# The projection's bias moved from TensorE to VectorE, which takes the product from four PSUM banks

## The chip, the core and the metric

The kernel runs on one core of a Trainium2 chip. A core has five engines with instruction queues of their own: TensorE (PE; its weight loads are PEld), VectorE (DVE), ScalarE (ACT), GpSimd (POOL) and SyncE (SP), which here issues most of the DMAs. They meet through semaphores. The metric is the device time of one execution in microseconds (us).

## What is computed

Four graph layers run over 6250 nodes, 256 channels and 100000 edges. The part that matters here is the end of each of the two attention layers of the first one:

```python
def _gat_layer(x, src, dst, ..., Wo, bo, b, lg, lb):
    ...
    out = jax.ops.segment_sum(msg, dst, num_segments=N).reshape(N, D)
    out = out @ Wo + bo + b
    mu = out.mean(-1, keepdims=True)
    var = out.var(-1, keepdims=True)
    out = (out - mu) / jnp.sqrt(var + EPS_LN) * lg + lb
    return out + x

def _bn_relu(x, g, bvec, relu=True):
    mu = x.mean(0)
    var = x.var(0)
    x = (x - mu) / jnp.sqrt(var + EPS_BN) * g + bvec
    return jnp.maximum(x, 0.0) if relu else x
```

D is 256, in 8 heads of 32 channels. Everything is float32.

## The kernel before

The program is a row of stages, each a block with a barrier at its end. `phase_project_norm` runs twice, as layer 1 and layer 2. It takes what attention left, the message sums of the nodes (`agg`), the rows carried over tile borders (`cagg`) and the self loops' rows (`x`, loaded from a table), each with a factor for a head (`fac`), and makes of them the projected, normalised rows and the channel sums for the batch norm.

The nodes lie in NT = 50 tiles of 128 partitions; CT = 5 tiles are a chunk, and there are NCK = 10 chunks. Each engine runs its own loop over chunks c and tiles n, written out by hand; that order is the whole schedule. For a chunk:

- **Weighing** (`weigh`, VectorE, four passes of 128x1280): `agg` times its factor (L1290), `x` times its factor (L1292), their sum (L1294), and the carried rows added (L1295). The carried rows are weighed by GpSimd (`carried_rows`, L1259) into `s2`, which has one buffer, so that it can start on a chunk only when the sum before it is made (`sum_ready`).
- **Turning**: TensorE transposes a tile (`turn`, L1353, two transposes) and ScalarE copies the result to SBUF (`copy_turned`, L1395).
- **Projecting** (`project`): a matmul of a row of ones with the bias row (L1362, one row of the array), and two matmuls with `Wo` (L1364), into one of two banks `psO`. ScalarE copies the product into `agg` (`keep`, L1399).
- **Statistics** (`stats`, VectorE, L1300 to L1305), of a chunk when its five keeps are done; ScalarE takes the root (`deviation`, L1414); VectorE makes factor and shift of it (`factors`, L1310 and L1311); ScalarE normalises tile by tile (`normalise`, L1404).
- **Finish** (VectorE, two passes of 128x1280): times `lg` (L1317), plus h (L1319). h is loaded by SyncE (`load_h`, which waits for the finish two chunks earlier, `y_ready`) and has `lb` added by GpSimd (`shift_h`, L1263).
- **Sums**: ScalarE squares a tile (`square`, L1410), and TensorE adds its rows and squares over the nodes by two matmuls (`sums`, L1370 and L1371).

In float32 every matmul shows as two records. TensorE turns tile n+1, projects tile n and sums tile n-20. ScalarE copies the turned tile n+1, keeps n, normalises n-10 and squares n-15, and takes the root of chunk c-1 at the end of chunk c. VectorE's loop is: factors(c-2), finish(c-3), stats(c-1), weigh(c+1). GpSimd does `carried_rows(c)` and then `shift_h(c-3)`.

## Time and profile before

| | |
|---|---|
| median of 3 runs | 8141.57 us (8141.2 to 8141.99) |
| the profiled execution | 8135.34 us |
| its span, first to last instruction | 8133.7 us |
| PE, PEld busy | 5761.5 us, 3891.1 us |
| DVE, ACT, POOL busy | 4586.6 us, 2378.3 us, 4573.6 us |
| stage in layer 1 | 1659 to 1866 us of the span |
| stage in layer 2 | 3150 to 3358 us of the span |

The span is from the first to the last instruction of one profiled execution; the time of the same execution lies a little above it, and the median of the other runs above that. A timeline row gives start, duration, engine, line, operation and tiles (written one first), a count where instructions are merged, and in brackets the idle time ahead of it with what ended it. "PEclk" is TensorE's granted clock, as a share of the full one.

### The profile page before, as it was taken

What the parts mean: (1) busy time and instruction counts of PE and PEld (TensorE: products, weight loads), DVE (VectorE), ACT (ScalarE), POOL (GpSimd) and SP (SyncE); (2) the same over time, 40 slices, a digit from 0 to 9 for tenths busy, and PEclk for the clock granted to TensorE, in tenths of its full rate; (3) what the DMA queues carried; (4) which work ended last, traced back from release to release, by engine and by line L of the source; (5) the groups of instructions that cost most, each with busy time, mean ns of one, the idle gap of its engine ahead of it and who ended that gap; (6) DMA issues with size and microseconds to landing.
All of it is one profiled execution on the core that took longest, in us unless ns stands there. A gap on an engine that the chain in (4) does not pass through costs nothing. (4 is left out here: it accounts for less than half of the span.)

```text
span 8133.7 us, 110772 instructions
## 1 busy us (share of the span) xinstructions
PE 5761.5 (71%) x22914; PEld 3891.1 (48%) x23071; DVE 4586.6 (56%) x9419; ACT 2378.3 (29%) x7407; POOL 4573.6 (56%) x4130
## 2 busy tenths in 40 slices
PE   3489888787888986667777899555565766666640
PEld 2155555455555553566666444444444434344320
DVE  4457777765777776744444322444447444444438
ACT  0256666434666661300000111000002222222212
POOL 0057777423777761157777000777761888888870
PEclk7589999878999996755555799777777888888875
DMA  1355554224554441211111233555542666666664
GB/s 41 88 165 136 135 136 135 78 62 141 136 136 135 134 119 48 87 43 31 31 31 31 89 119 118 134 131 131 131 121 73 67 69 68 68 68 68 68 91 162
DMA packets 547119, 784.12 MB, mean 96 GB/s; under 512 B 92084, under 2 KB 422917, under 8 KB 545566
## 3 DMA queue, kind: packets, MB, share of 16 engines
q0 software_dynamic: 265920, 476.22, 30.5%
q1 hardware_dynamic: 279662, 304.81, 12.3%
q14 instruction: 148, 1.21, 0.1%
q10 hardware_dynamic: 1348, 1.21, 0.0%
q8 instruction: 41, 0.67, 0.0%
HBM read 531.97 MB, written 249.93 MB: 96 GB/s over the span
## 5 line engine op out<-in xcount | busy, mean ns | idle before, releaser
L649 POOL DMA_INDIRECT at_x<-table,at_idx x1664 | 1590.2, 956 | 1112.4 <-ACT at_idx L762 569.7
L2465 POOL DMA_INDIRECT acc<-sc_rows,sc_idx x832 | 1358.7, 1633 | 298.4 <-DMA acc<-sc_rows,sc_idx 183.0
L1874 POOL DMA_INDIRECT gated<-rel_table,rel_idx x784 | 741.2, 945 | 845.2 <-ACT rel_idx L1920 606.6
L724 PE MATMUL at_psO<-at_x,at_main 128*128 128x273 f32 x3328 | 1002.7, 424 | 182.4 <-DVE agg L914 181.9
L1721 POOL DMA_INDIRECT conv_x<-conv_table,conv_idx x784 | 753.5, 961 | 393.3 <-issue 238.6
L2505 PE MATMUL sc_psR<-gated,sc_pick 128*128 x1664 | 601.2, 457 | 454.7 <-ACTq L2543 450.8
L1902 PE MATMUL rel_psO<-gated,rel_hot 128*128 x1664 | 596.4, 535 | 436.5 <-issue 220.8
L724 PEld LDWEIGHTS at_psO<-at_x,at_main 128*128 128x128 f32 x3328 | 578.0, 193 | 561.3 <-issue 452.4
L914 DVE TENSOR_TENSOR agg<-agg,at_psO 128x273 f32 x1664 | 724.9, 436 | 206.6 <-DVE agg L914 174.6
L1902 PEld LDWEIGHTS rel_psO<-gated,rel_hot 128*128 128x128 f32 x1664 | 455.2, 281 | 578.1 <-issue 480.2
L2505 PEld LDWEIGHTS sc_psR<-gated,sc_pick 128*128 128x128 f32 x1664 | 298.6, 212 | 747.6 <-issue 739.4
L2541 ACT COPY sc_rows<-sc_psR 128x257 f32<-128x257 f32 x832 | 310.5, 373 | 1121.1 <-POOLq L2464 1090.4
L810 ACT COPY at_row<-at_psO 1x273 f32<-1x273 f32 x1664 | 523.3, 373 | 323.0 <-PE at_psO L724 322.2
L1949 DVE TENSOR_TENSOR rel_sums<-rel_sums,rel_psO 128x256 f32 x832 | 349.7, 420 | 433.0 <-PE rel_psO L1902 330.6
L1758 PE MATMUL conv_psO<-conv_msg,conv_hot 128*128 x1664 | 381.9, 421 | 296.0 <-DVE conv_msg L1809 263.2
L905 DVE TENSOR_TENSOR at_x<-at_x,at_psE 128x512 f32<-128x512 f32 x832 | 560.6, 674 | 0.8 <-issue 0.8
L1758 PEld LDWEIGHTS conv_psO<-conv_msg,conv_hot 128*128 128x128 f32 x1664 | 362.8, 331 | 315.0 <-issue 315.0
L2608 DVE SCALAR_TENSOR_TENSOR sc_idxf<-sc_count,sc_delta 128x8 f32<-128x8 f32 x105 | 17.6, 167 | 722.3 <-POOLq L2464 721.9
L702 PE MATMUL at_psA<-a_ij,at_fullT 128*128 x3328 | 402.5, 256 | 0.0
L702 PEld LDWEIGHTS at_psA<-a_ij,at_fullT 128*128 128x128 f32 x3328 | 395.0, 195 | 0.0
L1745 PE MATMUL conv_psF<-w_radial,conv_attr 12*128 12x64 f32 x1568 | 359.5, 420 | 17.3 <-DMA conv_attr<-in_attr_T 17.3
L2107 PE MATMUL cr_psO<-cr_wr,cr_hT 128*128 128x512 f32 x800 | 371.6, 600 | 0.0
(425 smaller groups left out, 9282.9 us busy)
## 6 DMA issues: line engine op xcount, KB each, us to landing
at_place<-places SPq DMA_DIRECT2D x208, 256.0 KB, 3.7
rel_table<-cr_rows SPq DMA_DIRECT2D x50, 1024.0 KB, 4.4
at_x<-table,at_idx POOLq DMA_INDIRECT x1664
acc<-zeros SPq DMA_DIRECT2D x204, 128.5 KB
la_t<-acc SPq DMA_DIRECT2D x40, 642.5 KB, 6.6
acc<-sc_rows,sc_idx POOLq DMA_INDIRECT x832, 3.9
pj_x<-table SPq DMA_DIRECT2D x20, 640.0 KB, 4.2
conv_x<-conv_table,conv_idx POOLq DMA_INDIRECT x784, 2.4
```

Of the source, the lines that this page charges most:

```text
L649: pool.indirect_dma_start(x[b][:, j, 0:TABW], None, d.table[0:NR, :], bass.IndirectOffsetOnAxis(ap=idx[b][:, j:j + 1], axis=0)).then_inc(x ...
L702: nc.tensor.matmul(psA[:, j, :], fullT[:, j, :], m.a_ij[:, bass.ds(ns[j] * (2 * H) + H, H)], start=False, stop=False, skip_group_check=True)
L724: ins = nc.tensor.matmul(psO[j % BANKS][:, 0:AGG], main[b % 2][:, j, :], x[b][:, j, 0:AGG], start=True, stop=True)
L810: nc.scalar.copy(row0[b % 2][:, j, :], psO[j % BANKS][0:1, 0:AGG]).then_inc(copied, 1)
L905: nc.vector.tensor_tensor(v, v, psE[:, j:j + 2, :].unsqueeze(3).to_broadcast([P, 2, H, C]), ALU.mult).then_inc(rhs_ready, 1)
L914: nc.vector.tensor_tensor(to, to, psO[j % BANKS][:, 0:AGG], ALU.add).then_inc(acc_done, 1)
L1721: pool.indirect_dma_start(x[b][:, j, :], None, d.conv_table[:, :], bass.IndirectOffsetOnAxis(ap=idx[b][:, j:j + 1], axis=0)).then_inc(x_re ...
L1758: ins = nc.tensor.matmul(psO[b][j // (GROUP // 2)][:, j % (GROUP // 2), :], hot[b][:, j, :], msg[:, bass.ds(ts[j] * K, K)], start=True, st ...
L1874: pool.indirect_dma_start(x[:, at:at + D], None, d.rel_table[:, :], bass.IndirectOffsetOnAxis(ap=idx[r][:, j:j + 1], axis=0)).then_inc(x_r ...
L1902: ins = nc.tensor.matmul(psO[q][j % PER // (PER // 2)][:, j % (PER // 2), :], hot[b][:, j, :], x[:, bass.ds(ts[j] * D, D)], start=True, st ...
L2465: pool.indirect_dma_start(d.acc[k][0:NR + P, :], bass.IndirectOffsetOnAxis(ap=idx[b][:, j:j + 1], axis=0), rows[b % 2][:, j, :], None, com ...
L2505: nc.tensor.matmul(psR[j % 4][:, 0:K], pick[b % 2][:, j, :], m.gated[:, bass.ds(ns[j] * K, K)], start=True, stop=True).then_inc(r_ready, 1)
```

## The change

The bias rows `bo` and `b` are loaded to all 128 partitions instead of one, and VectorE adds them to each other. The matmul of the bias leaves `project`. `keep` moves from ScalarE to VectorE: it adds the bias row to the product and writes the sum into `agg`. `psO` has four banks instead of two. VectorE's keeps of chunk c are put as follows: one ahead of weigh(c+1), two between its second and third pass, one behind it, and one behind the finish, which itself goes behind the weighing; the statistics go ahead of it. The squares are taken a chunk later (n-20) and the sums too (n-25).

```diff
-        bias = sb("bias", [1, 2, D])
+        bias = sb("bias", [P, 2, D])
...
-        psO = [ps(f"psO{b}", [P, D]) for b in range(2)]
+        psO = [ps(f"psO{b}", [P, D]) for b in range(BANKS)]
...
-                sp.dma_start(bias[:, 0, :], w[f"bo{l}"].rearrange("(o n) -> o n", o=1)).then_inc(w_ready, 16)
-                sp.dma_start(bias[:, 1, :], w[f"b{l}"].rearrange("(o n) -> o n", o=1)).then_inc(w_ready, 16)
+                sp.dma_start(bias[:, 0, :], w[f"bo{l}"].rearrange("(o n) -> o n", o=1).to_broadcast([P, D])).then_inc(w_ready, 16)
+                sp.dma_start(bias[:, 1, :], w[f"b{l}"].rearrange("(o n) -> o n", o=1).to_broadcast([P, D])).then_inc(w_ready, 16)
...
-                def weigh(c):
+                def keep(n):
+
+                    dve.wait_ge(o_ready, n + 1)
+                    v.tensor_tensor(agg[:, n, 0:D], psO[n % BANKS][:], bias[:, 0, :], ALU.add).then_inc(kept, 1)
+
+                def weigh(c, between=()):
...
                     ch.link(v.tensor_tensor(heads(x[b][:]), heads(x[b][:]), f(c, 2), ALU.mult))
+                    for n in between:
+                        keep(n)
                     dve.wait_ge(carried, c + 1)
...
-                weigh(1)
-                for c in range(1, NCK + 3):
+                for c in range(NCK + 3):
+                    n = c * CT
                     if 0 <= c - 2 < NCK:
                         factors(c - 2)
+                    if 0 <= c - 1 < NCK:
+                        stats(c - 1)
+                    if c < NCK:
+                        keep(n)
+                    if c + 1 < NCK:
+                        weigh(c + 1, (n + 1, n + 2))
+                    elif c < NCK:
+                        keep(n + 1)
+                        keep(n + 2)
+                    if c < NCK:
+                        keep(n + 3)
                     if 0 <= c - 3 < NCK:
                         finish(c - 3)
-                    if c - 1 < NCK:
-                        stats(c - 1)
-                    if c + 1 < NCK:
-                        weigh(c + 1)
+                    if c < NCK:
+                        keep(n + 4)
...
-                    q = n % 2
+                    q = n % BANKS
                     pe.wait_ge(t_copied, n + 1)
 
-                    if n >= 2:
-                        pe.wait_ge(kept, n - 1)
-                    nc.tensor.matmul(psO[q][:], m.ones[0:1, :], bias[0:1, 0, :], start=True, stop=False)
+                    if n >= BANKS:
+                        pe.wait_ge(kept, n - BANKS + 1)
                     for k in range(2):
-                        ins = nc.tensor.matmul(psO[q][:], sT[q][:, k, :], wo[:, k, :], start=False, stop=(k == 1))
+                        ins = nc.tensor.matmul(psO[q][:], sT[n % 2][:, k, :], wo[:, k, :], start=(k == 0), stop=(k == 1))
...
-                        if 0 <= n - 4 * CT < NT:
-                            sums(n - 4 * CT)
+                        if 0 <= n - 5 * CT < NT:
+                            sums(n - 5 * CT)
...
-                def keep(n):
-                    act.wait_ge(o_ready, n + 1)
-                    nc.scalar.copy(agg[:, n, 0:D], psO[n % 2][:]).then_inc(kept, 1)
-
...
-                        if n < NT:
-                            keep(n)
                         if 0 <= n - 2 * CT < NT:
                             normalise(n - 2 * CT)
-                        if 0 <= n - 3 * CT < NT:
-                            square(n - 3 * CT)
+                        if 0 <= n - 4 * CT < NT:
+                            square(n - 4 * CT)
```

VectorE's order in layer 1 at c = 5, from the factors of chunk 3 to the weighing of chunk 6, before:

```order
L1310 RECIPROCAL pj_rs<-pj_rs 128x5
L1311 SCALAR_TENSOR_TENSOR pj_shift<-pj_mv,pj_rs 128x5
L1317 TENSOR_TENSOR agg<-agg,pj_par 128x5x256
L1319 TENSOR_TENSOR agg<-agg,pj_h 128x5x256
L1300 BN_STATS pj_st<-agg 128x6 x5
L1303 BN_AGGR pj_mv<-pj_st 128x2 x5
L1305 TENSOR_SCALAR pj_rs<-pj_mv 128x5
L1290 TENSOR_TENSOR pj_s<-agg,fac 128x1280
L1292 TENSOR_TENSOR pj_x<-pj_x,fac 128x1280
L1294 TENSOR_TENSOR pj_s<-pj_s,pj_x 128x1280
L1295 TENSOR_TENSOR pj_s<-pj_s 128x1280
```

The same place in the changed kernel, from the statistics of chunk 4 to the finish of chunk 2 (one more keep follows; L1287 is the keep, L1295 to L1302 the weighing, L1324 and L1326 the finish):

```order
L1307 BN_STATS pj_st<-agg 128x6 x5
L1310 BN_AGGR pj_mv<-pj_st 128x2 x5
L1312 TENSOR_SCALAR pj_rs<-pj_mv 128x5
L1287 TENSOR_TENSOR agg<-pj_psO,pj_bias 128x256
L1295 TENSOR_TENSOR pj_s<-agg,fac 128x1280
L1297 TENSOR_TENSOR pj_x<-pj_x,fac 128x1280
L1287 TENSOR_TENSOR agg<-pj_psO,pj_bias 128x256 x2
L1301 TENSOR_TENSOR pj_s<-pj_s,pj_x 128x1280
L1302 TENSOR_TENSOR pj_s<-pj_s 128x1280
L1287 TENSOR_TENSOR agg<-pj_psO,pj_bias 128x256
L1324 TENSOR_TENSOR agg<-agg,pj_par 128x5x256
L1326 TENSOR_TENSOR agg<-agg,pj_h 128x5x256
```

The finish has gone behind the weighing, and the keeps stand ahead of it, in its middle and behind it.

TensorE's order in layer 1 where the sums begin, before (L1353 turns, L1362 is the bias, L1364 the product, L1370 and L1371 the sums):

```order
L1353 MATMUL pj_psT<-ident,pj_s 128x128 x2
L1362 MATMUL pj_psO<-pj_bias,ones 128x256
L1364 MATMUL pj_psO<-pj_wo,pj_sT 128x256 x2
L1370 MATMUL pj_psS<-agg,node_mask 128x256
L1371 MATMUL pj_psS<-pj_sq,node_mask 128x256
L1353 MATMUL pj_psT<-ident,pj_s 128x128 x2
```

And in the changed kernel, five tiles later (L1369 turns, L1379 is the product, L1385 and L1386 the sums):

```order
L1369 MATMUL pj_psT<-ident,pj_s 128x128 x2
L1379 MATMUL pj_psO<-pj_wo,pj_sT 128x256 x2
L1385 MATMUL pj_psS<-agg,node_mask 128x256
L1386 MATMUL pj_psS<-pj_sq,node_mask 128x256
L1369 MATMUL pj_psT<-ident,pj_s 128x128 x2
```

A tile has one matmul less, and the sums come in at tile 25 instead of tile 20.

## Rows read from the trace of the kernel before

**Rows 1.** The page: the span, and the instructions in it.
```profile
span 8133.7 us, 110772 instructions
```

**Rows 2.** Timeline, layer 1's stage, both ends: start us, us, engine, line, operation, tiles, count.
```profile
1659.05 2.34 POOL L1259 TENSOR_TENSOR pj_s<-cagg,fac 128x1280 f32<-128x1280 f32 x1 [126.09 <-POOLq L1137]
1659.06 3.67 DVE L1290 TENSOR_TENSOR pj_s<-agg,fac 128x1280 f32<-128x1280 f32 x1 [0.52 <-PEq L1137]
...
1865.78 0.42 DVE L1334 TENSOR_SCALAR pj_s<-pj_psS 128x256 f32<-128x256 f32 x1 [5.13 <-PE pj_psS L1371]
```

**Rows 3.** Timeline of VectorE, layer 2's stage, first and last.
```profile
3150.34 3.67 DVE L1290 TENSOR_TENSOR pj_s<-agg,fac 128x1280 f32<-128x1280 f32 x1 [0.52 <-PEq L1137]
...
3357.72 0.42 DVE L1334 TENSOR_SCALAR pj_s<-pj_psS 128x256 f32<-128x256 f32 x1 [5.12 <-PE pj_psS L1371]
```

**Rows 4.** Busy time by stretch, layer 1: bounds, length, engines, clock, DMA.
```profile
1673.00:1690.00 17.00, 17.00 (x39) 10.10 (x39) 11.11 (x14) 3.02 (x9) 9.38 (x4) 0.50 0.16 48
```

**Rows 5.** Timeline of TensorE, layer 1, one tile early in the stage.
```profile
1694.04 1.22 PE L1362 MATMUL pj_psO<-pj_bias,ones 1*128 1x256 f32 x2
...
1695.19 2.08 PE L1364 MATMUL pj_psO<-pj_wo,pj_sT 128*128 128x256 f32 x4
...
1697.62 1.22 PE L1362 MATMUL pj_psO<-pj_bias,ones 1*128 1x256 f32 x2
```

**Rows 6.** Timeline of TensorE, layer 1, one tile late in the stage.
```profile
1772.34 0.38 PE L1353 MATMUL pj_psT<-ident,pj_s 128*128 128x128 f32 x2
...
1774.24 0.59 PE L1370 MATMUL pj_psS<-agg,node_mask 128*128 128x256 f32 x2
...
1775.11 0.38 PE L1353 MATMUL pj_psT<-ident,pj_s 128*128 128x128 f32 x2
```

**Rows 7.** Timeline of VectorE, layer 1, one chunk and its neighbours.
```profile
1741.57 0.19 DVE L1310 RECIPROCAL pj_rs<-pj_rs 128x5 f32<-128x5 f32 x1 [6.71 <-ACT pj_rs L1414]
...
1744.81 1.73 DVE L1300 BATCH_NORM_STATS2 pj_st<-agg 128x6 f32<-128x256 f32 x5
...
1747.12 1.48 DVE L1290 TENSOR_TENSOR pj_s<-agg,fac 128x1280 f32<-128x1280 f32 x1
...
1751.57 1.49 DVE L1295 TENSOR_TENSOR pj_s<-pj_s 128x1280 f32<-128x1280 f32 x1
1757.23 0.19 DVE L1310 RECIPROCAL pj_rs<-pj_rs 128x5 f32<-128x5 f32 x1 [4.17 <-ACT pj_rs L1414]
...
1761.21 1.73 DVE L1300 BATCH_NORM_STATS2 pj_st<-agg 128x6 f32<-128x256 f32 x5
```

**Rows 8.** Groups by line, layer 1's stage: count | busy us, mean ns | idle.
```profile
L1362 PE MATMUL pj_psO<-pj_bias,ones 1*128 1x256 f32 x100 | 46.8, 557 | 0.2 <-ACT pj_sT L1395 0.2
...
L1404 ACT ACTIVATE agg<-agg,pj_shift,pj_rs 128x256 f32<-128x256 f32 x50 | 30.0, 600 | 0.9 <-DVE pj_shift L1311 0.9
...
L1410 ACT ACTIVATE pj_sq<-agg 128x256 f32<-128x256 f32 x50 | 20.2, 411 | 21.0 <-DVE agg L1319 16.3 <-PE pj_psS L1371 3.6
```

**Rows 9.** The page: groups by line, whole program, same columns.
```profile
L1949 DVE TENSOR_TENSOR rel_sums<-rel_sums,rel_psO 128x256 f32 x832 | 349.7, 420 | 433.0 <-PE rel_psO L1902 330.6
```

**Rows 10.** Timeline of SyncE, GpSimd and VectorE, layer 1, where passes meet.
```profile
1811.64 19.44 SPq L1238 DMA_DIRECT2D pj_h<-in_x  x2
...
1815.98 3.50 POOL L1263 TENSOR_TENSOR pj_h<-pj_h,pj_par 128x1280 f32<-128x1280 f32 x1 [7.43 <-DMA pj_h<-in_x]
1816.77 4.06 DVE L1294 TENSOR_TENSOR pj_s<-pj_s,pj_x 128x1280 f32<-128x1280 f32 x1
1820.87 1.49 DVE L1295 TENSOR_TENSOR pj_s<-pj_s 128x1280 f32<-128x1280 f32 x1
```

**Rows 11.** Timeline of VectorE, layer 1, the last finish.
```profile
1857.63 1.49 DVE L1317 TENSOR_TENSOR agg<-agg,pj_par 128x1280 f32<-128x1280 f32 x1 [3.37 <-ACT agg L1404]
```

**Rows 12.** Busy time by stretch, the stage behind the projection.
```profile
1885.00:1888.80 3.80, 3.69 (x11) 2.52 (x10) 2.84 (x3) 1.54 (x5) 0.00 (x0) 0.50 0.51 172
1888.80:1892.00 3.20, 3.20 (x18) 2.60 (x17) 1.10 (x1) 1.84 (x8) 0.00 (x0) 1.00 0.01 3
```

## What the change is predicted to do

> **What bounds the kernel now.** The change touches one stage, the projection, which runs once in each of two layers. On the page I read the span first, 8133.7 us [rows 1]; the executions that carry it took 8135.34 us, and the median of the plain runs is 8141.57 us, 6.2 us more, which I add at the end. Then VectorE's timeline at the stage's ends: in layer 1 its first pass starts at 1659.06 and the first read of the finished sums at 1865.78, 206.7 us [rows 2]; in layer 2 it is 3150.34 to 3357.72, 207.4 us [rows 3]. So 414 us of the span, 5%, can move. Nothing before or behind overlaps it: a barrier stands on both sides.
>
> Inside the stage the limit changes half way. The table by stretches shows TensorE's granted clock at 0.50 (1.2 GHz) with PE busy all of 17 us [rows 4]; later the same four product records take half the time (the high level, 2.4 GHz) [rows 5, 6]. In the low part TensorE sets the pace: one tile takes 3.58 us, of which 1.15 us from the first bias matmul to the first weight matmul, and 2.43 us for the four product records and the next two transposes [rows 5]. Five tiles are 17.9 us, while VectorE has under 12 us of work. In the late part a tile with the sums takes 2.77 us, the two sums 0.87 us of it [rows 6], 13.9 us a chunk, yet chunks come every 16.4 us (statistics at 1744.81 and 1761.21) [rows 7]. There the loop is serial: VectorE waits for ScalarE's deviation, which stands behind all of ScalarE's copies of the chunk, and TensorE waits for VectorE's weighing. The wait of 4.17 us before L1310 is VectorE's part of that [rows 7].
>
> **The bias on TensorE.** Removed are 50 matmuls a layer of two records each, 46.8 us busy in layer 1 [rows 8]. At the low clock that is 1.15 us a tile, so TensorE's pace falls from 3.58 to 2.43 us, 12.2 us a chunk [rows 5]. At the high clock about half, 0.6 us, goes; a tile with sums is then some 2.15 us, 10.8 us a chunk. Both lie below what VectorE will need, so none of the 46.8 us counts in itself: what counts is what VectorE needs.
>
> **The keeps on VectorE.** Added are 50 additions a layer of 128x256 from PSUM. The nearest row is the same shape and source in a later stage, L1949, 420 ns [rows 9]. With the gap to the next instruction I take 0.45 us; 0.65 us is the upper bound, should each have 0.2 us of wait before it (L1949's 433 us idle are nearly all a wait for TensorE, which tells nothing of a satisfied wait). Five a chunk: 2.25 us, upper 3.25. VectorE's own work in a chunk, read off the free one: factors and finish 3.24 us (1741.57 to 1744.81; two passes of 1.47, so 0.30 for the factors and 2.94 for the finish), statistics 2.31 (to 1747.12), weighing 5.94 (to 1751.57 + 1.49) [rows 7]. Sum 11.49, with the keeps 13.74 us. ScalarE loses 5 x 0.37 us and with it VectorE's wait: the deviation is ready some 2.1 us behind the weighing (an estimate: transpose and copy of one tile, then 0.60 + 0.41 for normalise and square [rows 8] and the root), while VectorE is busy with a keep, a finish and a keep, 3.8 us.
>
> **GpSimd's passes come out of cover.** GpSimd has two passes a chunk on SBUF, 2.34 us (L1259) and 2.88 us (L1263). Now they lie mostly in VectorE's waits. Where they meet one of its passes with two SBUF inputs, one side stands: L1263 asked at 1815.98 in the middle of L1292, took 3.50 us instead of 2.88, and L1294 behind it took 4.06 instead of 1.49, 2.57 us lost; the very first L1290 took 3.67 us beside an L1259 of 2.34 [rows 2, 10], so a pass ends some 1.33 us behind the one it stood for. In the new order VectorE has no wait left to hide them. L1259 starts as a weighing ends; VectorE then does one keep (0.45) and comes to finish, which stands until 2.42 and ends its first pass at about 3.75 instead of 1.94: 1.8 us lost. L1263 needs the h chunk, whose load is issued when a finish ends and lands 4.34 us later (1811.64 to 1815.98) [rows 10]. The finish ends 5.2 us behind the weighing, so L1263 asks at 9.6 us, inside the new first weighing pass: 2.57 us lost. The chunk becomes 13.74 + 1.8 + 2.57 = **18.1 us**, more than the 16.4 of now. That is the price of the change, and the steady part loses by it.
>
> Here stands a rule. No row shows a VectorE instruction with PSUM and one SBUF input beside a GpSimd pass. The Trainium skill, "SBUF — State Buffer" (two physically separate sides), gives the shared port pair as an exclusive lock, taken by a VectorE instruction with two SBUF inputs and held to its end; by it a keep with its one SBUF input never stands. The trace agrees for the passes. If keeps did stand, the sum would barely move, since the finish behind the keep stands for the same pass anyway.
>
> **The chain, layer 1** (a weighing of chunk k ends at T(k); times of the profile).
> T1: the first product ends about 1671.0 (0.56 + 0.6 us behind 1667.8, then 1.87). From there one keep 0.45, weighing 5.94, two keeps 0.9, and GpSimd's three first passes 2.34 + 2 x 2.88 = 8.1 less 1.85 beside keeps and the wait for the first product: 1684.5. Now it is 1681.4, so 3 us are lost here. The two bias rows become 128 KB each, and push the loads behind them back by an estimated 1.2 us; that is within it.
> T1 to T4: after T the last tile's product is there 2.6 us later at the low clock (0.56 + 1.87 + drain); then keep 0.45, factors 0.30, statistics 2.31, keep 0.45, two passes 2.93, two keeps 0.9, two passes 3.0: 12.9 us. If the clock stays low throughout, the keep of the third tile waits 0.6 us more in each. With the mean, T4 = 1684.5 + 39.2 = 1723.7; now 1734.9, chunks of 19.8 us.
> T4 to T9: 5 x 18.1 = 90.5, T9 = 1814.2; now 1822.4 (1820.87 + 1.49) [rows 10].
> The tail: the product of tile 49 at T9 + 14.6 (one tile 2.6, one 3.4, four at 2.15); the finish of chunk 6 has run before its keep, at +16.3. Factors and statistics to +18.9; finish of chunk 7 with an L1263 in it to +24.4; factors of the last chunk +24.7; ScalarE's five normalise and square pairs, 1.01 each [rows 8], to +29.8. The last h was asked for at +24.4, lands at +28.8, its shift ends +31.7, the last finish +34.5. The squares and last sums follow it by 5.1 us as now (1860.65 to 1865.78): +39.6. Now this is 43.4 us, 3.4 of it the last finish waiting for normalise [rows 11], because squares of the chunk before stand in ScalarE's queue; the square put a chunk later takes that away. TensorE's sums from +14.6 on need 5 x 4.3 = 21.7 us, under it. End: 1814.2 + 39.6 = 1853.8, against 1865.8: **12 us less**. I take 11.6, as the last sums may run partly at the low clock.
> Layer 2 has the same rows and the same length: 23.2 us in all. 8135.3 - 23.2 + 6.2 = 8118.3, forecast **8118.5 us**.
>
> **Clock.** In the low part TensorE was busy without a gap and its clock stayed at 0.50; it rose as the sums came in. In the next stage, transposes and products without a one-row matmul took it from 0.50 to 1.00 after some 4 us of work [rows 12]. So I expect it to rise in the bursts of the new kernel early. It matters little while VectorE sets the pace.
>
> **Rivals.**
> Slower: the clock. With VectorE at 18.1 us a chunk TensorE has 7 us idle in each; if the clock then never rises, a tile with sums costs 2.43 + 2 x 0.87 = 4.17 us, 20.9 a chunk, above 18.1 (it decides from 3.62 us a tile). T9 is then T5 + 4 x 20.9 = 1825.4, and behind it come 20.9 and five chunks of sums of 8.7: 1889.8, 24 us a layer more than now, 8189 us. Against it: transposes, products and sums without a one-row matmul are the mix at which the clock rose as the sums came in and, without sums, in [rows 12]. The Trainium skill, "TensorE: Matmul & The Clock Gate" (A second HAM failure mode), warns that cycling through PSUM banks with small idle times makes the clock swing; by that rule this rival is the case. The trace so far bears it out only in short stretches. Chance 0.08.
> Nothing gained: keeps at 0.65 us, 9 us a layer, eat most of the 11.6: 8136. Chance 0.15. Or the bias did not matter, because waits I have not seen (ScalarE's normalise holding back a turned copy) take its place: 8141. Chance 0.07.
> Faster: GpSimd's second pass falls on keeps and statistics, and 2.57 x 5 = 13 us a layer are not lost: 8092. That needs the h load to land before 8.4 us behind the weighing, against 9.6. Chance 0.10.
>
> **Numbers.** Forecast 0.60, its own range 8105 to 8138 (T1 to T4 by 3 us, the tail by 4, the keeps part of the way to 0.65). The range over the cases, 8090 to 8150, leaves out the slower rival and the odd end of others. About 0.2%, 16 us, is what a measurement here can tell from none: under 8125.3 lie 0.48 of my forecast and the faster case, 0.58; above 8157.9 the clock rival and a little, 0.10; between, 0.32.
>
> **What would show it.** Right: VectorE nearly without idle from T4 on, chunks (first weighing pass to the next) of 13 us then 18 us; the first pass of finish at 3.3 us and the second weighing pass at 4 us. The stage 195 us instead of 206.7. Wrong: chunks of 16 us or less late (GpSimd hidden), VectorE waiting for TensorE's products late (the clock), keeps with idle time before each.

## The result, and the profile after

| | before | changed |
|---|---|---|
| median of 5 runs (lowest to highest) | 8141.99 us (8141.2 to 8151.95) | 8109.7 us (8107.34 to 8113.47) |
| ratio | | 0.9953, 95% interval 0.9942 to 0.9964 |
| the profiled execution | 8135.34 us, span 8133.7 | 8113.47 us, span 8111.5 |
| stage in layer 1, layer 2 | 206.7, 207.4 us | 187.8, 187.9 us |

The change takes 32.3 us off the median. The two stages, from the first weighing pass to the first read of the sums, lose 38.4 us together; in this pair of profiles the span lost only 22.2. Half of the 16 us between the two lies in the scatter stage far behind, which the change does not touch: it took 1634.0 us before and 1642.4 in the changed kernel. The rest lies in other stages. The first experiment comes back to that. So from here on the stage is measured in the profile, and the whole in ratios to the kernel before. Each ratio is taken against executions of the kernel before that went with it: their median was 8141.3 us for the first four experiments, 8142.3 for the next four and 8146.3 for the last four.

The answers to [rows 1 to 3]: the page, and VectorE's timeline at both ends of each layer's stage.

```profile
span 8111.5 us, 110370 instructions
...
1659.47 3.68 DVE L1295 TENSOR_TENSOR pj_s<-agg,fac 128x1280 f32<-128x1280 f32 x1 [0.53 <-PEq L1137]
...
1847.26 0.42 DVE L1350 TENSOR_SCALAR pj_s<-pj_psS 128x256 f32<-128x256 f32 x1 [5.69 <-PE pj_psS L1386]
...
3134.37 3.67 DVE L1295 TENSOR_TENSOR pj_s<-agg,fac 128x1280 f32<-128x1280 f32 x1 [0.53 <-PEq L1137]
...
3322.29 0.42 DVE L1350 TENSOR_SCALAR pj_s<-pj_psS 128x256 f32<-128x256 f32 x1 [5.69 <-PE pj_psS L1386]
```

Where in the stage? T(k) is the end of the fourth weighing pass of chunk k, as in the prediction; the pitches are T(k+1) - T(k) in layer 1, us:

| | to T1 | T1 to T4 | T4 to T9, each | tail |
|---|---|---|---|---|
| before | 22.3 | 13.8, 19.7, 19.9 | 18.2, 16.4, 16.4, 17.4, 19.1 | 43.4 |
| changed | 25.6 | 12.2, 12.0, 12.4 | 17.8, 17.8, 17.0, 17.8, 17.8 | 37.5 |

The gain lies between T1 and T4 (53.5 us become 36.6) and in the tail (5.9 less). To T1 3.3 us are lost, and from T4 to T9 it is 88.1 for 87.5: nothing. The table by stretches of the changed kernel, layer 1 (bounds, length, then PE, PEld, DVE, ACT, POOL busy, the granted clock, DMA), beside [rows 4]:

```profile
1673.00:1690.00 17.00, 7.92 (x29) 6.17 (x28) 14.71 (x16) 1.49 (x4) 13.05 (x4) 0.70 0.37 116
1690.00:1705.00 15.00, 11.03 (x47) 8.49 (x45) 13.10 (x30) 6.47 (x14) 2.34 (x1) 0.85 0.15 44
1705.00:1725.00 20.00, 11.73 (x40) 9.31 (x41) 17.61 (x29) 5.86 (x15) 4.68 (x2) 0.75 0.11 33
1725.00:1741.00 16.00, 5.82 (x26) 4.50 (x25) 15.79 (x25) 4.92 (x14) 4.42 (x2) 0.82 0.26 83
```

The last two of these stretches before:

```profile
1705.00:1725.00 20.00, 20.00 (x45) 11.94 (x46) 9.99 (x20) 7.36 (x19) 2.34 (x1) 0.50 0.11 33
1725.00:1741.00 16.00, 16.00 (x38) 9.60 (x37) 9.69 (x17) 6.50 (x18) 5.17 (x2) 0.50 0.29 83
```

Before, TensorE was busy all of the time at 0.50. Now it is busy for 36 to 74% of a stretch at a mean of 0.70 to 0.85. Its timeline shows the first rise, near 1674, and what a tile costs at either level:

```profile
1671.63 1.91 PE L1379 MATMUL pj_psO<-pj_wo,pj_sT 128*128 128x256 f32 x4
...
1673.76 1.20 PE L1379 MATMUL pj_psO<-pj_wo,pj_sT 128*128 128x256 f32 x4
...
1691.60 1.03 PE L1379 MATMUL pj_psO<-pj_wo,pj_sT 128*128 128x256 f32 x4
...
1692.68 1.03 PE L1379 MATMUL pj_psO<-pj_wo,pj_sT 128*128 128x256 f32 x4
```

A product and the next two transposes take 2.13 us at the low clock (1671.63 to 1673.76) and 1.08 at the high one (1691.60 to 1692.68), against 3.58 with the bias before, at the low clock [rows 5].

One late chunk of VectorE, with GpSimd's two passes, beside [rows 7, 10]:

```profile
1721.56 0.42 DVE L1287 TENSOR_TENSOR agg<-pj_psO,pj_bias 128x256 f32<-128x256 f32 x1
...
1721.73 2.34 POOL L1259 TENSOR_TENSOR pj_s<-cagg,fac 128x1280 f32<-128x1280 f32 x1 [10.04 <-DVE pj_s L1302]
1721.90 3.51 DVE L1324 TENSOR_TENSOR agg<-agg,pj_par 128x1280 f32<-128x1280 f32 x1
...
1725.44 1.49 DVE L1326 TENSOR_TENSOR agg<-agg,pj_h 128x1280 f32<-128x1280 f32 x1
...
1730.13 1.48 DVE L1295 TENSOR_TENSOR pj_s<-agg,fac 128x1280 f32<-128x1280 f32 x1
...
1731.44 2.91 POOL L1263 TENSOR_TENSOR pj_h<-pj_h,pj_par 128x1280 f32<-128x1280 f32 x1 [7.37 <-DMA pj_h<-in_x]
1731.53 4.17 DVE L1297 TENSOR_TENSOR pj_x<-pj_x,fac 128x1280 f32<-128x1280 f32 x1
1735.73 0.76 DVE L1287 TENSOR_TENSOR agg<-pj_psO,pj_bias 128x256 f32<-128x256 f32 x2
1736.40 1.48 DVE L1301 TENSOR_TENSOR pj_s<-pj_s,pj_x 128x1280 f32<-128x1280 f32 x1
...
1739.33 0.42 DVE L1287 TENSOR_TENSOR agg<-pj_psO,pj_bias 128x256 f32<-128x256 f32 x1
```

From keep to keep it is 17.77 us, and VectorE has no wait in it. Two passes stand: L1324 takes 3.51 us beside L1259, 2.02 more than L1326 behind it; L1297 takes 4.17 beside L1263, 2.68 more. The other 13.07 us are VectorE's own work. A keep costs 0.34 us from its start to the next instruction's (1721.56 to 1721.90; two in 0.67 at 1735.73). In the one pitch of 17.0 the pass L1263 came later, beside the two keeps, and L1301 stood for it by 1.9 us.

### The profile page after: what moved, and what is told of

It reads as the page before. It is cut to its first block and busy times, and to the rows that moved or that the text cites. A ratio compares the mean times of both kernels' runs of the same rounds, so it can differ in the third digit from the quotient of the medians.

```text
span 8111.5 us, 110370 instructions
## 1 busy us (share of the span) xinstructions
PE 5656.8 (70%) x22714; PEld 3862.9 (48%) x22871; DVE 4664.6 (58%) x9519; ACT 2347.2 (29%) x7307; POOL 4599.1 (57%) x4130
## 5 line engine op out<-in xcount | busy, mean ns | idle before, releaser
L1754 PE MATMUL conv_psF<-w_radial,conv_attr 12*128 12x64 f32 x1568 | 359.5, 419 | 17.5 <-DMA conv_attr<-in_attr_T 17.5
```

## The experiments

Two theories were to be told apart. **Clock**: the gain comes from TensorE's clock, which the one-row matmul of the bias held at the low level; that the keeps went to VectorE brings nothing. **Path**: as in the prediction, the gain comes from the bias's 1.15 us a tile and from what VectorE does meanwhile, and the clock is a side matter. As it turned out, the experiments leave something of both.

### The changed kernel once more

Nothing is edited.

> The changed kernel once more, as the measure for the others. In its profile the projection stage took 187.8 us in layer 1 (206.7 before) and 187.8 + 0.1 or so in layer 2, together 38 us less, but the span only 22 us less and the median of the runs 32 us less. Theory (the rest is scatter between executions of the stages with gathered transfers): the stages come out within 0.5 us of that again, the median lies 28 to 40 us under the kernel before. Rival (something behind the stage really got slower by 6 to 16 us): the scatter stage, 1634.0 us before and 1642.4 us after, is again 5 us or more longer here than in the kernel before.

Measured: 8106.97 us (8100.67 to 8108.87, 5 runs), ratio 0.9955 (0.9941 to 0.9969); stages 188.4 and 187.8 us; the scatter stage of this profile 1638.9 us. The stages come out the same within 0.6 us. The scatter stage is 3.5 us shorter than in the other profile of the same kernel, but still 4.9 longer than in the one profile of before, so this run alone does not refute the rival. The profiles of all runs do: from GpSimd's first to its last instruction in that stage it is 1603.5 to 1618.9 us in the eight profiles with VectorE's keeps and 1610.5 to 1619.4 in the six with ScalarE's. The two medians say 32 and 34 us of gain, and their intervals reach from 25 to 48; a single span is not good to 10 us here.

### The kernel before, without the bias matmul

```diff
-                    nc.tensor.matmul(psO[q][:], m.ones[0:1, :], bias[0:1, 0, :], start=True, stop=False)
...
-                        ins = nc.tensor.matmul(psO[q][:], sT[q][:, k, :], wo[:, k, :], start=False, stop=(k == 1))
+                        ins = nc.tensor.matmul(psO[q][:], sT[q][:, k, :], wo[:, k, :], start=(k == 0), stop=(k == 1))
```

> The kernel before without the bias matmul; the bias is left out of the result, all else as before (keeps on ScalarE, two banks, old order). It tells what TensorE's part gives alone. Theory A (with the matmul gone TensorE's clock rises within the first chunk, and the old serial loop is left): the early chunks fall from 19.8 us to about 14 us (statistics 2.3, weighing 5.9, and some 5 to 6 us until the chunk is kept), the late ones from 16.4 to about 15.5; some 20 us a layer less, 40 in all, about 8102 us, no worse than the changed kernel, which then gains nothing by moving the keeps. Theory B (VectorE's keeps between the passes carry the gain): the early chunks fall only to 17 us, the late ones stay, 8 to 10 us a layer, about 8123 us.

Measured: 8100.32 us, ratio 0.9949 (0.9934 to 0.9964); stages 184.8 and 185.0 us; pitches from T1 to T4 11.2, 11.9, 15.0, late ones 16.4 and a last one of 18.9, tail 39.8. With the keeps on ScalarE, two banks and the old order, taking the bias matmul out brings all that the change brings: 22 us a stage, 3 us more than the change. It does not say yet whether that is the matmul's time or the clock.

### The same bias matmul over all 128 rows

The bias tile has the bias in partition 0 and zeros below, and the ones have all rows, so the sum is the same and the matmuls are as many. The two bias rows are loaded to all partitions, as in the changed kernel.

```diff
...
+                ch.link(v.tensor_tensor(bias[:, 0, :], bias[:, 0, :], bias[:, 1, :], ALU.add))
+                v.tensor_scalar(bias[:, 0, :], bias[:, 0, :], m.is_p0[:, 0:1], None, ALU.mult).then_inc(bias_ready, 1)
...
-                    nc.tensor.matmul(psO[q][:], m.ones[0:1, :], bias[0:1, 0, :], start=True, stop=False)
+                    nc.tensor.matmul(psO[q][:], m.ones[:], bias[:, 0, :], start=True, stop=False)
```

> The kernel before with its bias matmul made one of all 128 rows of the array (ones times a tile whose first row is the bias and whose other rows are zero); same count, same columns, same order. Theory A (it is the one-row form that keeps TensorE's clock at 0.50): the clock rises within a few us of the first product, as in the stage behind; the early chunks fall from 19.8 to about 15 us, the stage is 12 to 17 us shorter in each layer, 8108 to 8118 us. Theory B (the clock stays low for another reason, and only taking TensorE's work away counts): the granted clock stays at 0.50 until the sums, the chunks at 19.8 us, time within 3 us of the kernel before.

Measured: 8106.63 us, ratio 0.9959 (0.9943 to 0.9974); stages 191.1 and 189.1 us. Its table by stretches, same columns:

```profile
1673.00:1690.00 17.00, 10.68 (x39) 8.63 (x39) 10.41 (x4) 3.16 (x9) 11.61 (x4) 0.70 0.51 153
1690.00:1705.00 15.00, 12.31 (x55) 9.97 (x55) 9.98 (x22) 6.31 (x17) 2.34 (x1) 0.88 0.20 63
1705.00:1725.00 20.00, 14.60 (x59) 11.40 (x58) 15.35 (x29) 10.52 (x30) 2.34 (x1) 0.83 0.22 66
1725.00:1741.00 16.00, 12.91 (x56) 10.74 (x56) 11.38 (x20) 6.89 (x20) 5.18 (x2) 0.89 0.30 83
```

No matmul was taken away, and the clock is at 0.70 to 0.89 where it was 0.50; the bias matmul, 1*128 before, shows 34.8 us busy in the stage instead of 46.8, though it does 128 times the multiplications. The pitches from T1 to T4 are 12.0, 12.5, 15.8. What cost the kernel before 35 us a run was that the matmul used one row of the array.

The one-row form costs in two ways, and this run changes both. One tile that still ran at the low clock:

```profile
1700.94 0.64 PE L1354 MATMUL pj_psT<-ident,pj_s 128*128 128x128 f32 x2
1701.37 1.06 PE L1363 MATMUL pj_psO<-pj_bias,ones 128*128 128x256 f32 x2
1702.22 1.89 PE L1365 MATMUL pj_psO<-pj_wo,pj_sT 128*128 128x256 f32 x4
1703.93 0.40 PE L1354 MATMUL pj_psT<-ident,pj_s 128*128 128x128 f32 x2
```

From transposes to transposes it is 2.99 us, against 3.58 with the one-row matmul at the same clock [rows 5]. So 0.59 us a tile, 2.9 a chunk, is the form's own time. The pitch fell from 19.7 to 12.5 us; by this estimate the larger part of it is the clock, and the clock alone was not isolated.

### The changed kernel with a one-row matmul put back

```diff
+                    nc.tensor.matmul(psO[q][:], m.ones[0:1, :], m.zeros[0:1, 0:D], start=True, stop=False)
                     for k in range(2):
-                        ins = nc.tensor.matmul(psO[q][:], sT[n % 2][:, k, :], wo[:, k, :], start=(k == 0), stop=(k == 1))
+                        ins = nc.tensor.matmul(psO[q][:], sT[n % 2][:, k, :], wo[:, k, :], start=False, stop=(k == 1))
```

> The changed kernel with a one-row matmul put back in front of each product (ones times a row of zeros, so that the result is the same). Theory A (one-row matmuls keep the clock low, and TensorE then sets the pace of the early chunks): granted clock 0.50 until the sums come in at tile 25, early chunks 17 to 18 us instead of 12.2, late ones 17.8 as they are; about 17 us a layer more than the changed kernel, about 8143 us, the whole gain gone. Theory B (the clock rises all the same): 1 to 3 us a layer more, 8112 to 8116 us.

Measured: 8158.28 us, ratio 1.0022 (1.0012 to 1.0031): 50 us over the changed kernel and slower than before. Stages 211.7 and 216.9 us.

```profile
1690.00:1705.00 15.00, 15.00 (x34) 9.08 (x34) 8.82 (x19) 1.49 (x4) 0.31 (x1) 0.50 0.10 35
1705.00:1725.00 20.00, 20.00 (x46) 11.53 (x45) 11.67 (x24) 5.68 (x13) 3.32 (x2) 0.50 0.12 33
1725.00:1741.00 16.00, 16.00 (x36) 9.47 (x36) 8.95 (x21) 4.23 (x11) 1.36 (x1) 0.50 0.14 41
1741.00:1760.00 19.00, 19.00 (x43) 10.86 (x42) 15.70 (x25) 5.78 (x15) 5.91 (x2) 0.50 0.23 70
```

TensorE is busy without a gap and the clock stays at 0.50, even one stretch longer than before, since the sums come a chunk later. With this the rest of the change stands alone, and it is a loss. It is also 15 us slower than Theory A said: T1 to T4 takes 54.1 us, as forecast, but T4 to T9 91.2 and 90.6 instead of 88.1, and the tails are 40.0 and 45.5.

This run puts back the matmul's time and its hold on the clock together. Either alone should cost little from T1 to T4: a tile without it takes 2.13 us at the low clock (above), and a tile with it some 1.9 at the high one (an estimate from the late tile of before, 2.77 less 0.87 for the sums [rows 6]), and both leave five tiles below the 12.4 us that VectorE needs. No run puts back one without the other.

The Trainium skill, "TensorE: Matmul & The Clock Gate" (What's actually happening), says that the clock gate goes by how busy the array has been. These rows do not agree with it as it stands: from 1690 to 1760 TensorE is busy for all of 70 us, at 0.50. Why the one-row form is different no run shows.

### The kernel before, with the sums a chunk later

```diff
-                for c in range(NCK + 4):
+                for c in range(NCK + 5):
...
-                        if 0 <= n - 4 * CT < NT:
-                            sums(n - 4 * CT)
+                        if 0 <= n - 5 * CT < NT:
+                            sums(n - 5 * CT)
...
-                        if 0 <= n - 3 * CT < NT:
-                            square(n - 3 * CT)
+                        if 0 <= n - 4 * CT < NT:
+                            square(n - 4 * CT)
```

> The kernel before with one part of the change alone: ScalarE's squares and TensorE's sums one chunk later; the bias product, two banks and ScalarE's keeps stay. Theory A: the tail falls from 43.4 to about 39 us as it did with the bias product over all rows (42.1 to 37.5), but the sums, which are what raises the clock, start a chunk later too, so that one more early chunk runs long (chunk pitches of 18 instead of 13.8 us): -4 and +2 to +4 us in a layer, median 8134 to 8144 us. Rival B: the later sums only shorten the tail, -8 us in two layers, 8130 to 8135 us.

Measured: 8142.67 us, ratio 0.9997 (0.9987 to 1.0006): no change. Stages 207.3 and 204.7 us; the pitch from T5 to T6 is 18.2 us instead of 16.4. TensorE's timeline where the sums begin:

```profile
1758.29 2.08 PE L1364 MATMUL pj_psO<-pj_wo,pj_sT 128*128 128x256 f32 x4
...
1763.73 1.06 PE L1370 MATMUL pj_psS<-agg,node_mask 128*128 128x256 f32 x2
...
1766.02 1.13 PE L1364 MATMUL pj_psO<-pj_wo,pj_sT 128*128 128x256 f32 x4
```

The clock rises in the first tile that has sums. In the kernel before it rose at 1745, with its first sums; a chunk later it is 1764. So the mix of a tile counts: with two sums in the tile the clock rises though the one-row matmul is there, with the one-row matmul, a product and two transposes it did not in 68 us. How soon it rises differs: with the one-row matmul put back into the changed kernel, the sums begin at 1767.25 and the clock rises only at the end of the second tile with sums (the third one's product takes 1.13 us, at 1775.08). The tail fell to 38.3 us in layer 2 but stayed at 43.7 in layer 1, where the clock was 0.62 from 1825 to 1840 us. TensorE had stood idle for 4.91 us before that stretch and then took two tiles with sums at the low level; ahead of the same tile in layer 2 it stood for 1.07 us and stayed at the high one.

### The bias over all rows, and the sums a chunk later

The edits of the last experiment and of the third together.

> The kernel before with the bias matmul over all rows of the array (as in the third run) and with the squares and sums a chunk later, as the change has them. It tells whether the later squares shorten the tail, as predicted (3.4 us a layer: the last finish no longer waits for a normalise that stands behind squares). Theory A: behind the last weighing 38 us instead of 41 to 42, 6 to 7 us in all, about 8100 us. Rival (the finish waits for the h load and its shift anyway): the tail within 1 us, 8105 to 8108 us.

Measured: 8096.3 us, ratio 0.9946 (0.9931 to 0.9962); stages 185.8 and 185.6 us; tails 37.5 and 37.7 us, against 42.1 and 41.1 with the old sums. The last finish, first with the bias over all rows alone, then with the later sums too:

```profile
1845.91 1.49 DVE L1317 TENSOR_TENSOR agg<-agg,pj_par 128x1280 f32<-128x1280 f32 x1 [3.37 <-ACT agg L1405]
```

```profile
1835.43 3.19 DVE L1317 TENSOR_TENSOR agg<-agg,pj_par 128x1280 f32<-128x1280 f32 x1 [0.93 <-ACT agg L1405]
```

The wait for normalise falls from 3.37 to 0.93 us, as the prediction had it. The same kernel also weighs the move of the keeps: here the keeps are ScalarE's, the bias is TensorE's, and the stage is 2 us shorter than in the changed kernel (the ratios, 0.9946 and 0.9953, do not tell the two apart). Moving bias and keeps to VectorE was not needed for the gain.

### Two banks instead of four

```diff
-    BANKS = 4
+    BANKS = 2
```

> The changed kernel with two banks for the product instead of four. Theory A (VectorE comes to each keep later than TensorE has made the product with two banks too, as TensorE needs 1.1 to 2.0 us a tile at the high clock): within 4 us of the changed kernel, 8103 to 8111 us. Theory B (VectorE takes a product only every few passes, so TensorE has to run ahead of it by four): TensorE stands for the bank, the keeps then wait for it, chunks 1 us or more longer and the clock falls more often: 8125 us or more.

Measured: 8098.46 us (8097.48 to 8110.06), ratio 0.9949 (0.9934 to 0.9964); stages 187.6 and 187.3 us, the same as with four (187.8 and 187.9). The intervals overlap, and the stages lie in Theory A's case; the median is below its 8103. TensorE now waits for a keep to free a bank, 18 times and 29.2 us in layer 1, where with four banks it waited for none; but its wait for the weighing falls from 77.2 to 46.0 us, so the wait has only moved. The four banks do nothing. The granted clock with two banks is 0.60, 0.89, 0.74, 0.68 in the four stretches, as uneven as with four; so the swing that the prediction took up from the Trainium skill, "TensorE: Matmul & The Clock Gate" (A second HAM failure mode), is there in small, but the run with half the banks has it too.

### The changed kernel without GpSimd's second pass

lb is one number for each channel, added to all nodes; the batch norm behind subtracts the mean over nodes, so it cancels.

```diff
-                    nc.gpsimd.tensor_tensor(h[c % 2][:], h[c % 2][:], par[:, 1, :].unsqueeze(1).to_broadcast([P, CT, D]), ALU.add).then_inc(shifted, 1)
+                    pool.sem_inc(shifted, 1)
```

> The changed kernel without GpSimd's pass L1263 over the h chunks (lb is left out of the result; loads and semaphores stay). It prices that pass. Theory A (each one makes VectorE stand for the shared way to SBUF, 2.6 to 2.7 us in its second weighing pass): chunks with it fall from 17.8 to 15.1 us, five in each layer, the second chunk (two such passes) from 16.9 to about 12, the tail by 2 to 4: 20 to 22 us a layer, 8062 to 8067 us. Rival (a product or a copy is late just behind it and takes its place): chunks of 17 us, 5 us a layer, about 8097 us.

Measured: 8068.29 us, ratio 0.9904 (0.9889 to 0.9919); stages 168.1 and 168.0 us. Late pitches are 15.1 instead of 17.8: 2.7 us each, the 2.68 that L1297 stood. More than half of a chunk's price in standing (4.70 us) is gone, and nothing took its place. From the start to T4 and in the tail another 4.5 and 2.5 us go.

### The kernel before without it

The same edit in the kernel before.

> The kernel before without GpSimd's second pass (L1263, the addition of a constant for each column, which the normalisation over all rows cancels). Theory A (in the kernel before, VectorE waits 4.17 us a chunk for ScalarE's keeps and TensorE's clock, so passes that stand for L1263 lie mostly inside a wait): a stage becomes 4 to 10 us shorter, median 8120 to 8134 us. Rival B: it brings what it brings in the kernel after, -20 us a stage, median 8100 us or less.

Measured: 8122.14 us, ratio 0.9971 (0.996 to 0.9983); stages 194.5 and 199.1 us, 12 and 8 less. T2 to T5 stand at 36.2, 55.9, 75.8, 94.0 us from the start, to the tenth the times of before: there TensorE set the pace and the pass lay in VectorE's waits. Only the late pitches (in layer 1 15.2 for 16.4 to 19.1) and the tail (39.2 for 43.4) gain. In the changed kernel the same edit is worth 20 us a stage. That is the price of cover: VectorE without a wait pays for every pass of GpSimd's.

### The finish between the keeps and the third weighing pass

```diff
                     for n in between:
                         keep(n)
+                    if done is not None:
+                        finish(done)
                     dve.wait_ge(carried, c + 1)
...
-                        weigh(c + 1, (n + 1, n + 2))
+                        weigh(c + 1, (n + 1, n + 2), c - 3 if c >= 3 else None)
...
```

> The changed kernel with one thing moved: the finish of chunk c-3 stands between the keeps in the middle of the weighing and its third pass, instead of behind the weighing. Behind a weighing VectorE then has keeps, factors and statistics, some 3.7 us and the wait for the fifth product, none of which has two inputs in SBUF but one of 5 elements; GpSimd's two passes, 5.2 us, start there, the h chunk having been asked for some 3 us before the weighing's end. Theory A (the passes are then covered): work 11.49 + 5 x 0.34 = 13.2 us, a wait of 1 to 2 us for the fifth product, chunks of 14.2 to 15.4 instead of 17.8: 12 to 18 us a layer less, 8072 to 8083 us. Rival (the h load lands too late or the passes meet the first weighing pass): chunks of 16.5 to 17.5, 8095 to 8103 us.

Measured: 8109.36 us, ratio 0.9958 (0.9945 to 0.9972); stages 190.7 and 190.6 us, late pitches 17.4. The finish no longer stands, but the chunk hardly falls: it lies in the rival's 16.5 to 17.5, for other reasons than the rival gave, and the median 6 us above its range. Of the 4.70 us saved, 2.15 go to the keep that waits for the fifth product, which the finish had covered before. The rest is in the timeline of both engines:

```profile
1746.35 2.89 POOL L1263 TENSOR_TENSOR pj_h<-pj_h,pj_par 128x1280 f32<-128x1280 f32 x1
1746.46 0.42 DVE L1287 TENSOR_TENSOR agg<-pj_psO,pj_bias 128x256 f32<-128x256 f32 x1 [2.15 <-PE pj_psO L1381]
1746.81 0.18 DVE L1319 RECIPROCAL pj_rs<-pj_rs 128x5 f32<-128x5 f32 x1
1747.02 2.24 DVE L1320 SCALAR_TENSOR_TENSOR pj_shift<-pj_mv,pj_rs 128x5 f32<-128x5 f32 x1
```

L1320 works on 5 elements and takes 2.24 us, because it has two inputs in SBUF and L1263 runs to 1749.24. Most times it takes 0.17. It could have been seen sooner: in the kernel before, its longest in layer 1 is 1.38 us, and in the changed kernel 2.63 (at 1830.38, in the tail, beside L1263). The keep at 1746.46 and the reciprocal behind it, with one SBUF input at most, run beside L1263 at their plain 0.42 and 0.18 us. I had looked for passes that collide and not for small instructions.

### The same, with the statistics ahead of the factors

```diff
-                    if 0 <= c - 2 < NCK:
-                        factors(c - 2)
                     if 0 <= c - 1 < NCK:
                         stats(c - 1)
+                    if 0 <= c - 2 < NCK:
+                        factors(c - 2)
```

> finish_moved with the statistics of chunk c-1 taken ahead of the factors of chunk c-2, so that the 5-element instruction of the factors comes later in the chunk, when GpSimd's pass of L1263 has ended. Theory A (in finish_moved that small instruction stood 2.24 us for the lock and the fifth keep waited for it): middle chunks 15.2 to 15.8 us instead of 17.4, stage 180 to 184 us instead of 190.7, median 8089 to 8100 us. Rival B: the factors come later, ScalarE normalises later and TensorE gets its turned tiles later, chunks stay at 17 us or more, median 8105 to 8115 us.

Measured: 8098.79 us (8089.03 to 8100.46), ratio 0.994 (0.9924 to 0.9957); stages 180.0 and 179.1 us, late pitches 15.4 (one of 16). The small instruction is back to its size, and all five statistics run beside L1263:

```profile
1743.76 2.89 POOL L1263 TENSOR_TENSOR pj_h<-pj_h,pj_par 128x1280 f32<-128x1280 f32 x1
```

```profile
1744.33 1.73 DVE L1309 BATCH_NORM_STATS2 pj_st<-agg 128x6 f32<-128x256 f32 x5
...
1746.87 0.17 DVE L1320 SCALAR_TENSOR_TENSOR pj_shift<-pj_mv,pj_rs 128x5 f32<-128x5 f32 x1
```

Eleven us a stage, for the order of a 5-element instruction. It computes all that the reference does. What is left in the chunk is the wait of 2.15 us for the fifth product.

### Without the second pass, and the first one held back

This is the changed kernel without GpSimd's second pass, with one wait more:

```diff
                     if c >= 1:
                         pool.wait_ge(sum_ready, c)
+                    if c >= 3:
+                        pool.wait_ge(rs_ready, c - 2)
```

> no_shift (the kernel after without L1263) with GpSimd's remaining pass L1259 made to start only when the variance of chunk c-3 has its deviation (a wait on rs_ready), so that it runs beside VectorE's statistics and keeps and not beside its passes with two operands in SBUF. Theory A (finish still stands 1.2 to 2.0 us for L1259 in each of the later chunks): chunks 5 to 9 fall from 15.1 to 13.2 to 13.6 us, stage 158 to 163 us instead of 168, median 8048 to 8058 us. Rival B: another pass stands for it, or ScalarE's normalise is what comes last there, chunks stay at 15 us, median 8064 to 8072 us; Rival C: VectorE's third weighing pass waits for GpSimd's, over 8075 us.

Measured: 8057.08 us (8048.61 to 8064.23), ratio 0.9891 (0.9875 to 0.9908); stages 159.2 and 162.0 us, late pitches 13.2 in layer 1 (the last 14.5) and 13.2 to 14.3 in layer 2. The wait, in `carried_rows`, makes GpSimd start later, so that its pass falls beside statistics and a keep:

```profile
1734.51 1.73 DVE L1309 BATCH_NORM_STATS2 pj_st<-agg 128x6 f32<-128x256 f32 x5
...
1737.02 0.41 DVE L1289 TENSOR_TENSOR agg<-pj_psO,pj_bias 128x256 f32<-128x256 f32 x1
1737.35 1.47 DVE L1297 TENSOR_TENSOR pj_s<-agg,fac 128x1280 f32<-128x1280 f32 x1
...
1750.59 1.48 DVE L1297 TENSOR_TENSOR pj_s<-agg,fac 128x1280 f32<-128x1280 f32 x1
```

```profile
1734.73 2.34 POOL L1261 TENSOR_TENSOR pj_s<-cagg,fac 128x1280 f32<-128x1280 f32 x1 [10.90 <-DVE pj_shift L1320]
```

13.24 us from chunk to chunk (1737.35 to 1750.59), which is VectorE's own 13.07 and little else. The finish no longer stands, as Theory A said. By the stages this is 9 and 6 us shorter than without the wait; the ratios alone don't tell the two apart (0.9889 to 0.9919 there). It is the fastest of all, 1.1% under the kernel before.

## Why the prediction was right, and where it was not

It said 8118.5 us, a range of 8090 to 8150, and faster by over 0.2% as the likeliest. The median is 8109.7, the ratio's interval lies wholly under 0.998. Direction and range held; the gain is 32 us where 23 was forecast, and 38 in the two stages. Every term of the sum came out shorter than forecast but the first. The terms, in layer 1, from the start of the stage:

| | predicted | measured |
|---|---|---|
| to T1 | 25.4 | 25.6 |
| T1 to T4 | 39.2 | 36.6 |
| T4 to T9 | 90.5 | 88.1 |
| tail | 39.6 | 37.5 |
| stage (11.6 of the 12 taken) | 195.1 | 187.8 |

**Keeps: mis-sized.** 0.45 us was taken, it is 0.34. It is most of why VectorE's own chunk is 13.07 us, not 13.74, which over five chunks is 3.3 us; GpSimd's passes take 1.7 of them back. The upper bound of 0.65 was far off.

**GpSimd's passes: right, as mechanism and nearly as size.** The prediction had the finish stand for L1259 by 1.8 us and the second weighing pass for L1263 by 2.57. It is 2.02 and 2.68, at the named instructions, and the pitch is 17.8 where 18.1 was given. This was the part that speaks against the change, and the runs without L1263 and with L1259 held back take the terms out one by one: 15.1, then 13.2.

**The bias: right for this kernel, with a cheaper way passed over.** The prediction had the tile fall from 3.58 to 2.43 us at the low clock, below what VectorE needs, and said of the clock that "it matters little while VectorE sets the pace". Between T1 and T4, where most of the gain lies, the rows bear that out. The last of the three chunks begins at the low level:

```profile
1711.76 0.42 DVE L1287 TENSOR_TENSOR agg<-pj_psO,pj_bias 128x256 f32<-128x256 f32 x1 [2.15 <-PE pj_psO L1379]
...
1714.71 0.42 DVE L1287 TENSOR_TENSOR agg<-pj_psO,pj_bias 128x256 f32<-128x256 f32 x1
...
1717.97 0.76 DVE L1287 TENSOR_TENSOR agg<-pj_psO,pj_bias 128x256 f32<-128x256 f32 x2
```

```profile
1711.94 1.91 PE L1379 MATMUL pj_psO<-pj_wo,pj_sT 128*128 128x256 f32 x4
...
1714.07 1.52 PE L1379 MATMUL pj_psO<-pj_wo,pj_sT 128*128 128x256 f32 x4
```

The keep at 1711.76 waits 2.15 us for a product at the low clock; the next three wait for none. Had TensorE gone on at 2.13 us a tile, the third product of the new chunk would have ended near 1718.1, just ahead of the keep at 1718.3 that reads it (an estimate). That chunk takes 12.4 us. In the one before it, 12.0, part of the fifth product ran at the high level and the keep waited 1.56 us. So the rise of the clock is worth some tenths of a microsecond in a chunk here. By this estimate nearly all of the 16.9 us gained from T1 to T4 would have come at the low clock too, from the one-row matmul's time: it was 1.45 us a tile (3.58 less 2.13) rather than the 1.15 taken, and with it gone TensorE no longer set the pace. Of the 2.6 us by which T1 to T4 was put too long, some 1.3 are the keeps, 0.4 is a wait of the third keep that never came, and 0.9 the wait for the fifth product, two thirds of it by the clock (estimates). Later it is different: at the low clock a tile with sums takes 3.84 us (product to product, 1757.73 to 1761.57), 19.2 a chunk (an estimate), above the 17.8 of VectorE, so there the changed kernel does need the clock up, and had it for long enough.

What was passed over is what the same rows meant for the kernel before. TensorE stood at 0.50 without a gap [rows 4], and rose in the next stage [rows 12]. The prediction read both, expected the clock to rise, and did not ask whether a rise would bring the gain with the matmul left in. It does: the matmul widened to all rows, with everything else as before, brings 0.9959 beside the change's 0.9953, by the clock and by 0.59 us a tile. Two different ways lead to the same time, and the change took the dearer one: with the keeps left on ScalarE the stage without the matmul is 3 us shorter still.

**The tail.** That the later squares take the last finish's wait away was right: it is 0.94 us where it was 3.37 [rows 11].

```profile
1836.88 3.17 DVE L1324 TENSOR_TENSOR agg<-agg,pj_par 128x1280 f32<-128x1280 f32 x1 [0.94 <-ACT agg L1415]
```

Of the 2.43 us gained 1.68 are lost again, since this pass now stands (3.17 for 1.49) for GpSimd's last L1263. The tail as a whole was put 2.1 us too long; it was not taken apart step by step. It holds a stand that the prediction did not have, L1318's 2.63 us.

**The rivals.** The slower clock did not come: the late stretches of the changed kernel are at 0.76 and above, though TensorE idles up to 8.4 us at a time; bursts mostly begin at the low level and are at the high one by the third tile. "Nothing gained" rested on keeps of 0.65 us. "The bias did not matter" is refuted by two runs. "GpSimd's pass hidden" is refuted by L1297's 4.17 us, and was then built by hand in the last experiments. The predicted price of four banks, none, held: with two the stage is the same.

## What to carry to other kernels

Where TensorE is busy without a gap and its granted clock still stays low, look at how many rows its matmuls use before rebuilding the schedule: here a bias row of one partition, with zeros in the other 127, gave what a rebuilt schedule gave. Where VectorE has no wait left, every GpSimd pass that meets an instruction with two SBUF inputs costs its full overlap; order VectorE so that instructions with one SBUF input (statistics, adds from PSUM) lie beside it, and count the small ones. A median over runs can't see which of five steps brought the gain; running parts alone showed that most of this change was not needed.

## What the runs showed of the hardware

- **A one-row matmul and the clock.** With one-row matmuls in the tile (two records in 1.22 us beside 2.08 of product and 0.64 of transposes) the clock stood at 0.50 over 68 us of unbroken work (1673 to 1741 us, kernel before); with the same matmuls at 128 rows it was 0.70 to 0.89, and put back it was 0.50 again. With two sums added to a tile it rose within the first such tile in two traces and within the second in a third. Not tried: how many rows are enough.
- **Five elements that wait 2 us.** A SCALAR_TENSOR_TENSOR of 128x5 with two SBUF inputs took 2.24 us beside a GpSimd pass, 0.17 alone. The Trainium skill, "SBUF — State Buffer" (SBUF: two separate sides), has the lock go by inputs and not by size, and this row agrees. The run also settles what no row of before showed: an addition with one input in PSUM takes 0.42 us beside a GpSimd pass, as alone.
- **Back to back.** An addition of 128x256 from PSUM shows as 0.42 us and costs 0.34 where the next instruction waits for nothing.
- **A matmul of 128 rows can be cheaper than one of one row:** 435 ns a record for 557 over the stage, and not by the clock alone. From the bias matmul's start to the product's it is 0.85 us with 128 rows and 1.15 with one row at the low clock, 0.44 and 0.62 at the high one. Around the one-row matmul the weight loads stand for 0.33 and 0.65 us a tile at the low clock, around the wide one they show no such gap; the cause was not looked for.
